# Masked head-output copies shared between VectorE and ScalarE, and the value split moved to GpSimd, in an 8-head attention ring

**Profile.** One profiled execution on the slowest core, in us unless ns is written; L12 is line 12 of the kernel. 1 busy time (PEld: TensorE's weight loads), 2 busy tenths in 40 slices (PEclk: granted clock), 3 DMA queues, 4 the chain that ended last, 5 costly groups with the idle time before them and its releaser, 6 DMA issues. The chain is left out here.

```text
span 729.1 us, 15105 instructions
## 1 busy us (share of the span) xinstructions
PE 565.8 (78%) x5579; PEld 380.3 (52%) x5579; DVE 538.5 (74%) x1045; ACT 312.3 (43%) x613; POOL 382.3 (52%) x325
## 2 busy tenths in 40 slices
PE   5399756698648837964714788999999999878897
PEld 5277622254335414433512355667667667666795
DVE  4836899849986995998696667776776776667653
ACT  2433200132123113212401557886887887534554
POOL 5523444606562762658967255666786666642221
PEclk9999987959959977995755789999999999999998
DMA  6311000000000000000411000000000000000000
GB/s 188 104 37 30 30 30 0 0 1 1 1 0 1 0 0 0 0 0 0 144 58 30 0 2 2 2 2 2 2 3 2 2 2 2 2 1 2 2 6 27
DMA packets 14171, 13.07 MB, mean 18 GB/s; under 512 B 3120, under 2 KB 11936, under 8 KB 14112
## 3 DMA queue, kind: packets, MB, share of 16 engines
q1 hardware_dynamic: 14112, 12.25, 5.8%
HBM read 11.72 MB, written 0.52 MB: 17 GB/s over the span
## 5 line engine op out<-in xcount | busy, mean ns | idle before, releaser
L1406 POOL TENSOR_TENSOR attn<-work,attn 128x512 f16<-128x512 f32 (+1 forms) x96 | 142.0, 1481 | 89.7 <-ACT attn L1213 89.5
L756 DVE TENSOR_TENSOR work<-banks,gatev 128x512 f32<-128x512 f32 x120 | 79.0, 681 | 14.6 <-PE banks L506 14.2
L1306 DVE TENSOR_REDUCE nmax<-banks 128x2 bf16<-128x1024 f32 x64 | 77.8, 1216 | 3.0 <-PE banks L1058 1.9
L504 PE MATMUL banks<-weights,xbTh 128*128 128x512 f16 x120 | 49.2, 410 | 29.8 <-DVE work L756 28.0
L884 POOL TENSOR_TENSOR work<-work 128x512 f32<-128x512 f32 x24 | 30.7, 1280 | 63.0 <-DVE work L756 60.8
L1210 ACT ACTIVATE work<-banks,maskbias 128x512 f32<-128x512 f32 x64 | 44.2, 691 | 42.0 <-PE banks L1084 42.0
L1994 PE MATMUL banks<-ident,work 128*128 128x128 f32 x276 | 51.5, 323 | 9.7 <-DVE work L2194 3.0
L529 PE MATMUL banks<-attn 64*128 64x256 f16 x64 | 20.7, 338 | 47.9 <-ACT work L670 38.8
L670 ACT ACTIVATE work<-banks,nm 128x256 f32<-128x256 f32 x64 | 26.7, 473 | 62.4 <-DVE nm L781 62.4
L1102 PE MATMUL banks<-work,attn 128*128 128x65 f16 x512 | 52.0, 196 | 1.6 <-POOL attn L1406 1.0
L1102 PEld LDWEIGHTS banks<-work,attn 128*128 128x128 f16 x512 | 48.3, 100 | 8.1 <-POOL attn L1406 4.5
(11 more groups left out here) (321 smaller groups left out, 1842.0 us busy)
## 6 DMA issues: line engine op xcount, KB each, us to landing
stage<-in_L_ffn_w SPq DMA_DIRECT2D x8, 512.0 KB, 3.9
stage<-in_L_ffn_Wkv SPq DMA_DIRECT2D x4, 640.0 KB, 4.0
stage<-in_L_ffn_Wq SPq DMA_DIRECT2D x2, 640.0 KB, 4.7
xt<-in_x SPq DMA_DIRECT2D x1, 512.0 KB, 4.2
ct<-in_ctx SPq DMA_DIRECT2D x1, 512.0 KB, 5.6
wo<-in_L_xattn_Wo SPq DMA_DIRECT2D x1, 512.0 KB
stage<-in_L_xattn_Wv SPq DMA_DIRECT2D x1, 512.0 KB, 3.5
stage<-in_L_xattn_Wq SPq DMA_DIRECT2D x1, 512.0 KB, 3.5
```

What stands on the lines that cost most here:

```text
L504: pe.matmul(o, xh, wh, start=True, stop=False)
L756: dve.tensor_tensor(heads8(m.prod[:, k, e, :]), heads8(bank_pj[c % 2][:, :]), wide(g, DH1), ALU.mult).then_inc(s.prod_ready, 1)
L1306: dve.tensor_reduce(m.nmax[:, p % 2, i, :], banks[:, 6:8, :], AX.X, ALU.max, negate=True).then_inc(s.c_max_done, 1)
L1406: pool.tensor_tensor(m.Pl[:, p % 2, kts, :], m.Pf[:, kts, :], m.Ph[:, p % 2, kts, :], ALU.subtract).then_inc(s.c_P_lo, 1)
```

**Old kernel.**

| what | value |
|---|---|
| time, median of 3 runs | 730.49 us (728.23 to 730.67) |
| the profiled execution: its time, its span | 730.84 us, 729.1 us |
| busy PE, DVE, ACT, POOL | 565.8, 538.5, 312.3, 382.3 us |
| L814, a masked copy on DVE (128x512 f32), x40 | 44.3 us, mean 1172 ns; shortest 676, median 682, longest 3365 ns |
| granted TensorE clock, mean | 0.882 |

**Reference program.**

```python
ss = sigmoid(x @ Ws).reshape(b, t, H, E)          # H, E, DH = 8, 5, 64
sd = sigmoid(x @ Wd).reshape(b, t, H, E)
ms, md = _topk_mask(ss, 3), _topk_mask(sd, 3)
q = einsum('bthed,bthe->bhtd', q5, sd * md)        # k and v likewise, with ss * ms
attn = softmax(einsum('bhid,bhjd->bhij', q * scale, k))
out = einsum('bhij,bhjd->bihd', attn, v)
o5 = einsum('bthd,dm->bthm', out, Wo).reshape(b, t, H, E, DIM)
return einsum('bthem,bthe->btm', o5, md)
```

**Modification.** In the loop, DVE makes three of the five masked copies of a tile and ACT makes the other two, head by head: 32 activations of 128x64 for the two tiles, each with one column of the mask as its scale. They are placed behind ACT's work of steps 0, 1 and 2, as 12, 12 and 8 activations. POOL's halving additions wait for both engines. After the last batch DVE still makes all five. The low halves of the values, two subtractions of 128x512, go from DVE (after its step 1) to POOL, behind the six sums of the next batch and ahead of the halving additions.

```diff
+        ACT_E, MASK_PIECE = 2, 12
...
+            def masked(b, piece):
+
+                todo = [(i, e, h) for i in range(I) for e in range(E1 - ACT_E, E1) for h in range(H1)]
+                for n, (i, e, h) in enumerate(todo):
+                    if n // MASK_PIECE != piece:
+                        continue
+                    if n % (ACT_E * H1) == 0:
+                        act.wait_ge(s.O_free, b * O1 + (O1 + RING))
+                        act.wait_ge(s.prod_free, SUMS + b * GROUPS + (SUMS + i - 1))
+                    r = slice(DH1 * h, DH1 * h + DH1)
+                    at = G1 + h * E1 + e
+                    ins = act.activation(m.prod[:, i, e, r], m.ho[:, i, r], ACT.Copy, scale=m.topm[:, b * I + i, at:at + 1])
+                    if n % (ACT_E * H1) == ACT_E * H1 - 1:
+                        ins.then_inc(s.z_masked, 1)
...
                     if h == 0:
                         high_v(b + 1)
+                    if h < 3:
+                        masked(b, h)
                     if h == 3:
                         copy_z(b, 0)
...
-            def copies_z(b, i, z_group):
+            def copies_z(b, i, z_group, in_ring=True):
...
-                for e in range(E1):
+                for e in range(E1 - ACT_E if in_ring else E1):
                     ins = dve.tensor_tensor(heads8(m.prod[:, i, e, :]), heads8(m.ho[:, i, :]), wide(md[:, :, e], DH1), ALU.mult)
                 ins.then_inc(s.z_ready, 1)
...
-            split_v(0)
...
                     if h == 0:
                         copies_z(b, 1, z_group + 1)
-                    if h == 1:
-                        split_v(b + 1)
...
+            def split_v(b):
+                for i in range(I):
+                    pool.wait_ge(s.v1hi_ready, b * I + (i + 1))
+                    pool.tensor_tensor(m.v1l[:, i, :, 0:DH1], heads8(m.acc[:, 2, i, :]), m.v1h[:, i, :, 0:DH1], ALU.subtract).then_inc(s.v1lo_ready, 1)
...
                     for k in range(SUMS):
                         sums(b + 1, k)
+                    split_v(b + 1)
...
                 for i in range(I if more else 1):
                     pool.wait_ge(s.z_ready, b * I + (i + 1))
+                    if more:
+                        pool.wait_ge(s.z_masked, b * I + (i + 1))
...
             for k in range(SUMS):
                 sums(0, k)
+            split_v(0)
```

More of the change, by code:

```diff
@@ L379, in build @@
         s.z_ready = sem("z_ready")
+        s.z_masked = sem("z_masked")
         s.z_sum = sem("z_sum")
@@ L770, in split_qk @@
                 ins.then_inc(s.T_free, 1)
[L772 to L775, removed]
             def step(b, h, more):
@@ L859, in dve_b @@
             for i in range(I):
-                copies_z(B - 1, i, z_group + i)
+                copies_z(B - 1, i, z_group + i, False)
             dve.wait_ge(s.z_ready, B * I)
```

**Outcome.** Change in run time: -0.4%.

The changed kernel takes 729.81 us (median of 20 runs, 727.9 to 731.28), the kernel before 731.9 us (median of 20, 727.62 to 740.96). The ratio is 0.996, with a 95% interval of 0.9941 to 0.998: faster by some 3 us (1.5 to 4.3), where 719 us was forecast and 713 to 727 allowed.

What follows compares the result with a forecast made beforehand. POOL's halving additions, waiting for ACT's masked copies, were to bound each turn instead of DVE: 3.6 us less in three turns, 10.8 us, and under 1 us ahead of the loop, giving 719 us, 8 in 10 between 713 and 727.

Steps and rivals of the forecast that it cites:

- 3.6 us in each of three turns, 10.8 us: Loop: each turn's last addition to x ends near 285.2 us instead of 288.85, counted in full for three turns.
- The further term, under 1 us ahead of the loop: Ahead of the loop: under 1 us gained because DVE no longer splits the first values.
- the chain inside a turn: Loop turn: ACT's small activations end near 270.2 us, then POOL's halving additions to 282.4, then the last addition near 285.2.
- the forecast had 9.2: Loop turn: POOL's halving additions begin at 270.2 us, the turn's first masked copy being at about 261 us.
- it had 12.2: Loop turn: POOL's halving additions take 6.1 us for each of two tiles, ending at 282.4 us.
- it had 2.8: Loop turn, behind POOL's halving additions: transpose, copy, projection and addition to x take about 2.8 us, as before.
- estimated at 0.20 us apiece: ACT in the loop: 0.20 us per small activation, the first 12 ending near 268.5 us, the first tile's last four near 270.2.

**Why the prediction was wrong.**

**Main cause.** GpSimd's exit from the loop hardly moved (342.22 us after the change, 342.02 before), and the end follows it. Behind the loop GpSimd splits five chunks of weights (3.2 us each) and then makes a reciprocal root that VectorE's normalization for the next block needs. In the changed kernel VectorE came to that normalization 8.64 us sooner and waited 7.96 us for the root, and began at 360.54 us instead of 361.14. With three of the five splits moved ahead of the loop the changed kernel took 722.68 us instead of 729.81, inside the range that had been forecast; with one moved it took 725.57. The same move, made where it does not hinder VectorE, brought the kernel before nothing (ratio 1.0019, 0.9984 to 1.0055).

**The step that failed** is the multiplication "3.6 us in each of three turns, 10.8 us". It carried one turn's gain on the chain from GpSimd through TensorE to VectorE, three times over, to the end of the kernel, without asking what stands behind the loop and on which engine. In the last turn VectorE's last addition to x came 5.8 us sooner, counted from the turn's first masked copy, but GpSimd finished 3.0 us later (20.91 us after that copy instead of 17.87), since the change makes it subtract the values and wait for ScalarE first. The two earlier turns became 2.4 and 2.1 us shorter. Together GpSimd left the loop 1.5 us sooner, counted from the loop's first masked copy (144.25 us against 145.74). That is what could reach the end, and the measured ratio, 0.996 (0.9941 to 0.998), is 1.5 to 4.3 us. Before, VectorE reached the normalization only 0.9 us behind GpSimd's root: two engines were level at the loop's end, and relieving VectorE could bring its normalization forward by no more than that 0.9 us and GpSimd's own 1.5 us. From the loop's first masked copy to this normalization it was 164.86 us before and 162.57 us after, 2.3 us less. The further term, under 1 us ahead of the loop, did not show (54.72 us before and 55.27 us after, from about 142 us to the loop's first masked copy, at a granted TensorE clock that differed).

**What was right: the chain inside a turn.** It was forecast that GpSimd's halving additions would take over from VectorE as the bound, held back by ScalarE's share of the copies, and that the last addition to x would come 3.6 us forward. In the turn that was looked at they waited 2.72 us for ScalarE, and the addition came 3.68 us sooner. That the size was met to 0.1 us is luck. Counted from the turn's first masked copy, the halving additions began after 9.76 us where the forecast had 9.2; they took 11.1 us for both tiles where it had 12.2; and what stands behind them took 3.3 us where it had 2.8. These errors cancel, and in the other two turns the addition came 2.66 and 5.80 us sooner. ScalarE's small activations (128x64, one mask column as scale) were estimated at 0.20 us apiece and came every 0.24 us (12 in 2.96). The Trainium skill, page "ScalarE: Activation LUTs", section "What ACT_TABLE_LOAD costs", gives for one ACTIVATE 186 ns, 93 ns for a pointer operand and 0.833 ns an element, with some 93 ns of overlap back to back. An estimate from these figures is 332 ns for one and 239 ns from one to the next; the trace agrees, with a median of 343 ns (337 to 355) and 0.24 us.

**What was mis-sized: a turn.** The forecast took the 3.6 us as the turn's whole shortening. The second turn gave 1.55 us of them back before the next masked copies, for the first projections behind the last addition to x came more slowly. In the 5 us behind that addition (285 to 290 us after the change, 289 to 294 us before) TensorE was granted 0.66 of full speed after and 1.00 before:

```profile
286.77 0.63 PE L506 MATMUL banks<-weights,xbTh 128*128 128x512 f16 x1
287.20 0.63 PE L507 MATMUL banks<-weights,xbTh 128*128 128x512 f16 x1
```

```profile
290.50 0.38 PE L504 MATMUL banks<-weights,xbTh 128*128 128x512 f16 x1
290.71 0.38 PE L505 MATMUL banks<-weights,xbTh 128*128 128x512 f16 x1
```

The first two rows are the changed kernel, where these matmuls began 0.43 us apart, at 1.2 GHz; the other two are the kernel before, 0.215 us apart, at 2.4 GHz. Spare matmuls early in the turn raised the clock for a while and did not help (715.21 us against 712.72 without): TensorE then stood idle for 2.56 us while it waited for GpSimd, and was at 1.2 GHz again at the projections. Whether work in that gap would have kept the clock stays open.

**The parts.** Neither part needed the other. With the value split on GpSimd alone the kernel took 726.72 us, with the masked copies on ScalarE alone 726.92; GpSimd left the loop 143.97 and 144.29 us after the first copy, as with both (144.25). Each part by itself ended the collision that had stretched VectorE's five copies to 7.41 us and its two subtractions to 4.93: with the split on GpSimd five copies took 3.08 us, with the copies shared the two subtractions took 1.28 us. With two copies in five on ScalarE, GpSimd waited 2.72 us for them. With one in five it did not wait, left the loop 5 us sooner, and the kernel took 724.5 us with all five weight splits still behind the loop, and 712.72 us with three moved (the kernel before, timed beside them: 731.85 and 731.03 us). With three splits moved and no copy on ScalarE it took 721.07 us, and 722.68 us with two in five, so the gain of ScalarE's help hangs on how much it gets. That both parts together are slower than either alone is not shown: the medians are 3 us apart, but the intervals overlap (0.9941 to 0.998 against 0.9897 to 0.9967 and 0.9912 to 0.9973).

**What to carry to other kernels.**

Work that is taken off one engine in a loop comes out at the end only if the engine that the next stage waits for also leaves the loop sooner; so look up, for each engine, when it leaves the loop and what it does next, and compare how early each reaches the first point where they meet. When several engines come to that point nearly level, the forecast of a relief is about the smallest lead (here 0.9 us, and 1.5 us by which GpSimd itself came sooner), not the chain's gain times the turns. Fixed work behind the loop on the engine that receives the load (here five splits of 3.2 us) is best moved first to idle time of that engine in which it hinders no other.

**What the runs showed of the hardware.**

VectorE and GpSimd hinder each other when both work from SBUF, and not when VectorE's first operand comes from PSUM. Five masked copies took 7.41 us when they met GpSimd's halving additions, and 3.08 us when they began ahead of its value split (which then took 3.60 us instead of 2.39); two subtractions took 1.29 us alone and 3.61 us beside its weight splits; eight copies took 11.42 us instead of 5.66. GpSimd pays too: its three additions for a tile ended 6.10 us after they began when VectorE copied or subtracted beside them, and 5.44 us when it did not. The gate products, which read one operand from PSUM, took 1.28 us for two beside GpSimd's sums and 1.29 us with GpSimd idle. The Trainium skill, page "SBUF — State Buffer", section "Who interferes with whom", says that a VectorE instruction with two SBUF inputs contends with a GpSimd instruction that reads SBUF, and that "Issue order, not op shape, decides who blocks"; the traces agree, with the longest copy of the kernel before at 3365 ns against a shortest of 676, and with the copies that began ahead of GpSimd's split.

The granted clock differs between runs of one and the same kernel, and the time goes with it: the kernel before took 728.57 us at a mean of 0.892 and 737.04 us at 0.868 in one series. A difference of 3 us between two kernels is no larger than that, and was judged here by intervals over many runs.
